# Paced loads, held-back q, a third x1 buffer, earlier taps of v and last chunks summed on chip, in an eight-core conv and attention kernel

**Trace summary.** One profiled execution on the slowest core, in us unless ns is written; L12 is line 12 of the kernel. 1 busy time (PEld: TensorE's weight loads), 2 busy tenths in 40 slices (PEclk: granted clock), 3 DMA queues, 4 the chain that ended last, 5 costly groups with the idle time before them and its releaser, 6 DMA issues.

```text
span 777.1 us, 15220 instructions; the slowest of 8 cores (766.4 to 777.1 us)
## 1 busy us (share of the span) xinstructions
PE 675.4 (87%) x4093; PEld 551.6 (71%) x4093; DVE 554.2 (71%) x820; ACT 505.2 (65%) x1197; POOL 243.3 (31%) x313
## 2 busy tenths in 40 slices
PE   0487999999779999999987999999999999999781
PEld 0476888888567887888766897888875555556451
DVE  4587899995056656665653357898888999999852
ACT  1285999998426566656654688888876665655441
POOL 3200000000004344443440336666661332323223
PEclk9878999999969999999998999999999999999896
DMA  6964666211336555656521111111210677777658
GB/s 165 266 149 100 152 164 159 65 56 56 121 97 202 179 176 172 182 171 183 159 102 54 55 56 55 56 56 55 55 56 0 81 98 99 94 106 98 92 77 113
DMA packets 44434, 86.08 MB, mean 111 GB/s; under 512 B 5432, under 2 KB 7232, under 8 KB 44352
## 3 DMA queue, kind: packets, MB, share of 16 engines
q1 hardware_dynamic: 32400, 60.18, 24.7%
q0 software_dynamic: 11520, 24.33, 22.2%
q10 hardware_dynamic: 432, 0.59, 0.2%
HBM read 43.41 MB, written 41.68 MB: 109 GB/s over the span
## 4 chain that ended last, share of the span: by engine, by line
PE 60%; DVE 13%; issue 11%; ACT 9%; DMA 3%; SPq 2%; DVEq 1%; ACTq 0%; POOL 0%; POOLq 0%
PE bank L812 7%; DVE ring L1427 6%; PE bank L795 4%; PE bank L621 4%; PE bank L695 4%; PE bank L682 4%; PE bank L660 4%; PE bank L662 4%; PE bank L780 4%; PE bank L802 4%; PE bank L689 3%; PE bank L623 3%; PE bank L622 3%; PE bank L834 3%; ACT ring L1019 2%
## 5 line engine op out<-in xcount | busy, mean ns | idle before, releaser
L1427 DVE SCALAR_TENSOR_TENSOR ring<-plane_a,taps,ring 128x1016 f32<-128x1016 f32 (+1 forms) x112 | 144.4, 1295 | 5.2
L1198 DVE SCALAR_TENSOR_TENSOR ring<-plane_a,taps,ring 128x1016 f32<-128x1016 f32 (+1 forms) x105 | 131.6, 1275 | 6.0 <-DVE ring L1198 0.9
L1517 POOL TENSOR_TENSOR ring_r<-ring,ring_r 128x512 fp32r<-128x512 f32 x31 | 39.5, 1275 | 199.6 <-ACT ring_r L996 199.6
L621 PE MATMUL bank<-ring_r,weights_high 128*128 128x512 f32 x160 | 84.5, 528 | 17.7 <-ACT ring L1002 15.8
L1406 DVE TENSOR_TENSOR ring<-ring,bank 128x260 f32<-128x260 f32 x128 | 46.0, 418 | 42.2 <-ACT ring L1052 37.9
L660 PE MATMUL bank<-ring,plane_a 128*128 128x128 f32 x256 | 54.0, 295 | 23.7 <-DVE ring L1214 20.9
L1565 POOL DMA_DIRECT2D out<-ring x31 | 27.0, 872 | 125.8 <-DVE ring L1480 105.2
L623 PE MATMUL bank<-ring_r,weights_high 128*128 128x512 f32 x160 | 63.5, 397 | 0.0
L622 PE MATMUL bank<-ring_r,weights_low 128*128 128x512 f32 x160 | 63.4, 396 | 0.0
L812 PE MATMUL bank<-ring,squares 128*128 128x260 f32 x256 | 62.9, 389 | 0.2 <-DVE ring L1406 0.2
L660 PEld LDWEIGHTS bank<-ring,plane_a 128*128 128x128 f32 x256 | 42.5, 209 | 24.5 <-issue 24.5
(11 more groups left out here) (163 smaller groups left out, 1768.4 us busy)
## 6 DMA issues: line engine op xcount, KB each, us to landing
out<-ring POOLq DMA_DIRECT2D x63, 256.0 KB, 5.4
q_scratch<-ring SPq DMA_DIRECT2D x32, 256.0 KB, 2.2
ring<-q_scratch SPq DMA_DIRECT2D x32, 256.0 KB, 2.8
ring<-in_x SPq DMA_DIRECT2D x32, 256.0 KB, 3.4
out<-ring SPq DMA_DIRECT2D x32, 256.0 KB, 2.5
v_scratch<-ring SPq DMA_DIRECT2D x32, 256.0 KB, 2.0
plane_a<-v_scratch SPq DMA_DIRECT2D x32, 256.0 KB, 2.6
plane_a<-in_x SPq DMA_DIRECT2D x14, 512.0 KB, 6.9
```

The lines of the kernel that those rows point to most:

```text
L621: mm(out, left[0], right[1], start=True, stop=False)
L1198: v.scalar_tensor_tensor(out=whole_of(parts(n), own[m]), in0=tap_rows(n, own[m]), scalar=taps0[:, own[m]:own[m] + 1], in1=whole_of(parts(n ...
L1427: v.scalar_tensor_tensor(out=held, in0=tap_rows(n, own[m]), scalar=taps1[:, own[m]:own[m] + 1], in1=held, op0=ALU.mult, op1=ALU.add).then_ ...
```

**Starting point.**

| before | |
|---|---|
| median of three runs | 778.5 us |
| the profiled execution's own time | 778.6 us |
| its span, slowest core (all cores 766.4 to 777.1) | 777.1 us |
| PE busy | 675.4 us (87%) |
| DVE busy | 554.2 us (71%) |
| ACT busy | 505.2 us (65%) |
| POOL busy | 243.3 us (31%) |
| DVE taps of v, one instruction (112 of them) | 1295 ns |
| 256 KB accumulated into the output, issue to landing | 5.4 us |
| 256 KB of x1 stored to the output, issue to landing | 2.5 us |
| x for one pair (512 KB), issue to landing | 6.9 us |

**Task.**

```python
# layer 0
e = depthwise3x3(x + position) + conv_b
xf = (e - mean_c(e)) * rsqrt(var_c(e) + 1e-5) * ln_g + ln_b
q, k, v = relu(xf @ q0), relu(xf @ k0), xf @ v0
context = k.T @ v                         # per head, over all 16384 pixels
out = (q @ context) / max(q . ksum, 1e-6)
x1 = out @ proj_w.T + proj_b + x
# layer 1
q, k, v = W_qkv x1
attn = softmax((q k.T) * scale_s)         # channels x channels, per head
out_s = W_proj_s (attn v + depthwise3x3(v))
s = W_ff2 gelu(W_ff1 x1)
out_f = W_proj_f irfft2(rfft2(x1) * rfft2(s))
result = x1 + out_s * sigmoid(W_gfs out_f + b_gfs) + out_f * sigmoid(W_gsf out_s + b_gsf)
```

**Change tried.**

- The loads of x: pieces beyond the second wait for the weights' issue, which waits for piece 1, and each from piece 4 on waits until an earlier piece has its position added. The second half of the first pair is placed after four of the first half's taps.
- q of chunks 25 to 31 is not made in stage 1's loop: their normalized input stays in seven separate slots, q of four chunks is made between the stages, q of the last three in the first turns of stage 2. `scale_shift` of these chunks waits for the conv of pair 14, whose seed slots they take.
- x1's high part has three buffers (two before), its low part two (three before).
- Six pairs of v are convolved in stage 3 (five before), at three taps in two turns there and 13 in five turns in stage 4 (4 in 3, and 11 in 4).
- For chunks 28 to 31 both gated parts are summed on DVE. Chunks 28 and 29 need one accumulating DMA each; for 30 and 31, x1 is read back, added on DVE, and the sum stored without accumulation.
- The small corner buffer of `pack` has its own memory.

The semaphore declarations are left out.

```diff
@@ -200,6 +200,7 @@
...
         mix = sb("mix", [128, 128])
+        corners = sb("corners", [128, 2, 2 * GROUP])
         bank = ctx.enter_context(nc.psum_tensor("bank", [128, 8, 512], F32))
@@ -242,7 +243,8 @@
...
         def seeds(n): return (32, 34)[n % 2]
-        def xf(t): return 18 + t % 2
+        first_held, early_held = 25, 4
+        def xf(t): return 18 + t % 2 if t < first_held else (32, 33, 29, 31, 15, 18, 19)[t - first_held]
         def k_t(t): return 20 + t % 2
         def parts(n): return (22, 24, 0, 2)[n % 4]
         def part(t): return parts(t // 2) + t % 2
@@ -254,9 +256,9 @@
         def gram_parts(t): return 0 + 2 * (t % 2)
         def out_low(t): return (5, 10)[t % 2]
         def out_high(t): return 6 + t % 2
-        def x1_high(t): return 18 + t % 2
+        def x1_high(t): return (18, 19, 15)[t % 3]
         def x1_out(t): return 20 + t % 2
-        def x1_low(t): return (15, 32, 33)[t % 3]
+        def x1_low(t): return 32 + t % 2
         def v_out(t): return (29, 34, 35)[t % 3]
         def out_t(t): return 24 + t % 2
         def gelu(t): return 30 + t % 2
@@ -272,7 +274,6 @@
         def prod(t, i): return 14 + 4 * (t % 2) + i
         def left(t): return 22 + t % 2
         def odd_part(t): return 24 + t % 2
-        def corner(t): return 30 + t % 2
         def convs_v(n): return (26, 28, 32, 34, 0, 2)[n % 6]
@@ -286,7 +287,9 @@
         def outf_low(t): return 30 + t % 2
         def gate_s(t): return 24 + t % 2
-        early_pairs, pair_slots = 5, 6
+        early_pairs, pair_slots = 6, 6
+        first_summed, first_whole = STEPS - 4, STEPS - 2
+        def x1_back(t): return t - first_whole
         def rows_of(image, t):
@@ -473,8 +479,8 @@
...
         conv_first = sem("conv_first")
-        x_in = [sem(f"x_in{i}") for i in range(PAIRS)]
-        placed = [sem(f"placed{i}") for i in range(PAIRS)]
+        x_in = [sem(f"x_in{i}") for i in range(8)]
+        placed = [sem(f"placed{i}") for i in range(8)]
         position_in = sem("position_in")
@@ -549,17 +555,20 @@
             def load_piece(n):
-                load_rows(piece_rows(n), x_in[n])
+                load_rows(piece_rows(n), x_in[n % len(x_in)])
...
             load_piece(1)
+            sp.wait_ge(x_in[1], 16)
             for i, name in enumerate(WEIGHTS):
...
             for n in range(2, pieces_ahead):
+                if n > 2:
+                    moved(sp, placed, n - 3)
                 load_piece(n)
             def load_q(t):
@@ -579,7 +588,7 @@
...
                     load_piece(t // 2 + pieces_ahead)
-                if t == STEPS - 4:
+                if t == first_held - 1:
                     for n in range(3):
@@ -594,8 +603,14 @@
...
-            skewed([(0, store_q)])
-            skewed([(0, after(3, load_q)), (5, store_x1), (2, after(3, load_x)), (7, store_v)])
+            def store_late_q(t):
...
+                if t < STEPS - first_held - early_held:
+                    store_q(first_held + early_held + t)
...
+            for t in range(first_held + early_held):
+                store_q(t)
+            skewed([(0, after(3, load_q)), (3, store_late_q), (5, store_x1), (2, after(3, load_x)), (7, store_v)])
@@ -609,6 +624,17 @@
             skewed([(0, load_v)])
+            done(sp, out_s_made, 2 * (PAIRS - 4) - 1)
+            for i in range(2):
+                sp.dma_start(flat(x1_back(first_whole + i)), image_rows(out, first_whole + i)).then_inc(x1_back_in[i], 16)
...
+            halves = [slice(0, CHUNK // 2), slice(CHUNK // 2, CHUNK)]
+            sp.wait_ge(summed, first_whole - first_summed + 1)
+            sp.dma_start(image_rows(out, first_whole), flat(gated_s(first_whole))).then_inc(whole_stored, 16)
+            for i, some in enumerate(halves):
+                sp.wait_ge(summed, first_whole - first_summed + 2 + i)
+                sp.dma_start(image_rows(out, STEPS - 1)[:, some], flat(gated_s(STEPS - 1))[:, some]).then_inc(whole_stored, 16)
+            sp.wait_ge(whole_stored, 48)
             for sems in (f_added, s_added):
@@ -697,18 +723,21 @@
             skewed([(2, last_two_at_once(turn_normed)), (0, center), (0, turn_weights), (0, prepare), (3, add_context), (2, last_two_at_once(make_k)),
-                    (2, before(STEPS - 2, make_q))])
-            make_q(STEPS - 2)
-            make_q(STEPS - 1)
...
+                    (2, before(first_held, make_q))])
+            make_q(first_held)
             pe.wait_ge(small_dve, 1)
             nc.tensor.transpose(bank[:, 6, 0:128], ctx_x[:, :], square("ident")).then_inc(small_pe, 1)
+            make_q(first_held + 1)
             pe.wait_ge(small_dve, 2)
             mm(bank[:, 6, 0:128], ctx_t[:, :], weight("v0"), start=True, stop=True).then_inc(small_pe, 1)
...
-            all_done(pe, q_done)
+            make_q(first_held + 2)
+            make_q(first_held + 3)
             pe.wait_ge(small_dve, 3)
...
+            def make_late_q(t):
...
+                if t < STEPS - first_held - early_held:
+                    make_q(first_held + early_held + t)
             def read_out(t):
@@ -751,6 +780,8 @@
...
                 done(pe, gelu_done, t, 1)
+                if t == 0:
+                    all_done(pe, q_done)
                 mm_split(bank[:, 5, :], (high("ff1"), low("ff1")), (rounded(x1_high(t)), rounded(x1_low(t)))
@@ -781,7 +812,7 @@
...
-            skewed([(0, read_out), (1, turn_out), (2, project), (3, turn_x1), (4, make_ff1), (4, add_gram), (5, make_s),
+            skewed([(0, read_out), (1, turn_out), (2, project), (0, make_late_q), (3, turn_x1), (4, make_ff1), (4, add_gram), (5, make_s),
                     (4, make_v)])
             def columns(t):
@@ -924,7 +955,7 @@
...
                     return
-                act.wait_ge(placed[n], 16)
+                moved(act, placed, n - 1)
                 pair_done(act, conv0, t, 2)
@@ -952,8 +983,13 @@
             def scale_shift(t):
                 done(act, normed, t)
-                done(act, k_made, t, 2)
-                done(act, q_made, t, 2)
+                if t < first_held:
+                    done(act, k_made, t, 2)
+                    done(act, q_made, t, 2)
+                else:
+                    done(act, k_made, first_held - 1)
+                    done(act, q_made, first_held - 1)
+                    pair_done(act, conv0, STEPS - 4)
                 op(flat(xf(t)), bank[:, turned_bank(t), :], ACT.Identity, bias=vector("ln_b"), scale=vector("ln_g")).then_inc(scaled, 1)
             def finish_k(t):
@@ -978,9 +1014,14 @@
             skewed([(9, scale_shift), (8, normalize), (7, square_up), (7, keep_weights), (2, make_seed),
-                    (9, finish_k), (9, before(STEPS - 2, finish_q))])
-            finish_q(STEPS - 2)
-            finish_q(STEPS - 1)
+                    (9, finish_k), (9, before(first_held, finish_q))])
+            for t in range(first_held, first_held + early_held):
+                finish_q(t)
...
+            def finish_late_q(t):
...
+                if t < STEPS - first_held - early_held:
+                    finish_q(first_held + early_held + t)
             def copy_out(t):
@@ -992,7 +1033,7 @@
             def round_x1(t):
                 done(act, x1_done, t)
-                done(act, v_made, t, 2)
+                done(act, v_made, t, 3)
                 op(rounded(x1_high(t)), flat(x1_out(t)), ACT.Copy).then_inc(x1_high_done, 1)
             def copy_v(t):
@@ -1022,9 +1063,11 @@
...
                 done(act, s_made, t, 2)
+                if t < 2:
+                    all_moved(act, q_stored)
                 op(flat(gelu(t)), bank[:, 5, :], ACT.Gelu).then_inc(gelu_done, 1)
-            skewed([(5, copy_v), (1, copy_out), (3, copy_x1_t), (4, make_gelu), (2, round_x1), (5, before_last(keep_s))])
+            skewed([(5, copy_v), (1, copy_out), (0, finish_late_q), (3, copy_x1_t), (4, make_gelu), (2, round_x1), (5, before_last(keep_s))])
             def exponents(t):
@@ -1076,13 +1119,14 @@
             def first_last_taps(t):
-                n, j = (t - 7) // 5, ACT_TAPS[1][0]
-                if (t - 7) % 5 < 2 and 0 <= n < early_pairs:
-                    half = (t - 7) % 5
+                j = ACT_TAPS[1][0]
+                for n in range(early_pairs):
+                    half = t - 6 - 14 * n // 3
                     if half == 0:
                         v_rows_in(n)
-                    ins = op(four(flat(convs_v(n) + half)), tap_half(2 * n + half, j), ACT.Copy, scale=taps1[:, j:j + 1])
-                    if half:
+                    if half in (0, 1):
+                        ins = op(four(flat(convs_v(n) + half)), tap_half(2 * n + half, j), ACT.Copy, scale=taps1[:, j:j + 1])
+                    if half == 1:
                         ins.then_inc(seeded_v, 1)
             def copy_out_s(t):
@@ -1120,7 +1164,7 @@
             def later_last_taps(t):
-                n = t // 2 + pair_slots
+                n = t // 2 + pair_slots + 1
```

(58 more changed lines are left out.)

**Estimate beforehand.** The prediction took PE to set stage 2 and fill stage 3, and DVE to fill stage 4. Terms 9 + 2 + 12 + 5 + 9 = 37 us took 778.5 to about 742, stated as 743; range 733 to 757 us.

**Effect.** New time over old: 0.9436, so faster.

The changed kernel takes 734.03 us (median of four runs, 733.45 to 734.76) and the kernel before 777.95 us beside it. The ratio is 0.9436, with a 95% interval of 0.942 to 0.9453. The prediction was 743 us. Runs in which one die of the chip was held at a lower clock are left out of all comparisons here.

A forecast was written before the change was run, and what follows sets the result against it.

The forecast's parts named there:

- 9 us at the head: First stage: DVE's conv chain starves for position rows; pacing the loads starts its first taps about 1.3 us earlier, 9 us.
- 2 for q: Last seven chunks of stage 1: about 1 us of PE and 0.6 us of ACT less each, less waits, net 2 us.
- 12 for stage 2: Stage 2, set by PE: a third x1_high buffer ends PE's 13.4 us wait for copy_v, say 12 us.
- 5 for the taps: Stages 3 and 4: seven taps of 1.29 us, 9 us, move into DVE's idle time in stage 3; net 5 us.
- 9 at the end: After PE's end: summing on chip and storing directly ends the span at 767.5 instead of 777.1 us, 9 us.
- the price of a turn, 0.52 us: Stage 2: PE's 13.4 us wait for copy_v, spread over 26 turns, is the saving per turn.
- pacing lets pieces 1 and 2 and their additions land ahead of the other six: Head of the first stage: early x pieces get position rows sooner, so DVE's first taps start about 1.3 us earlier net.
- the wait of `scale_shift`: Stage 1, chunk 25: ACT's scale_shift waits for DVE's conv of pair 14, about 3 us.
- PE at 55.90 of 60 us then limits stage 4: Stage 4: with seven taps moved out of DVE, PE's busy time becomes the limit; part of the net 5 us.
- The ways in which the time could have ended on the other side: scale_shift's wait, serial waits on placed pieces and denser stage 3 DVE work stall PE; near 784 us, slower 0.03.

**Why the prediction was right in its direction and short in its sizes.**

The prediction said 743 us (733 to 757) by a sum of five terms: 9 us at the head, 2 for q, 12 for stage 2, 5 for the taps, 9 at the end. The measured time, 734.0 us against 778.0, lies at the low edge of the range. One term failed, two were half of what they should have been, and the errors partly cancelled; that the sum still lay so near is in part luck. Its arithmetic has small slips: half a microsecond in 28 turns is 14 us and not 13, and no row gives more than 6.89 us of DVE's waiting at the head for the 9 us.

**The main cause is the third buffer for x1's high part.** The prediction saw the mechanism: ACT's rounding of x1 waited for PE's make_v (the product that makes v) of the same turn, with copy_v, which frees PE's bank, queued behind it, and PE waited for copy_v. Put alone into the kernel before, the buffer took it from 778.4 to 752.0 us; taken out of the changed kernel, it cost 24 us. The turn of stage 2, the time from one chunk to the next, is 5.97 us with two buffers and 5.24 us with three, in every combination. The step that was mis-sized is the price of a turn, 0.52 us. It was read from the idle time of PE's rows, 13.4 us in 26 waits. But that idle time is counted from the modelled end of the last matmul (302.66 + 0.60 us), while the next one could have started 0.36 us after the last group's start. The delay is the distance of the starts: 1.09 us against 0.36, which is 0.73 us a turn. Over 27 turns that is 20 us instead of the 12 forecast. In the kernel before, the three turns behind them also went from 14.2 to 11.0 us in all, and together that is what stage 2 shows: 23 us there (202.1 against 178.9 us), and 22 us between two and three buffers in the changed kernel (198.7 against 176.6). With the buffer alone the slowest core also came about 2 us nearer to the others, which makes most of the 26. The trace shows why the drawn end misleads: matmuls of 512 columns start 0.23 us apart (301.28 and 301.51 us) and are drawn 0.39 us long. The Trainium skill, in "TensorE: Matmul & The Clock Gate", section "Back-to-back issue gap", gives N / 2.4 + 2.5 ns for the gap between isolated warm matmuls, 216 ns for 512 columns, and 131 ns for a sustained stream. The trace is near the first and not the second.

**The head, 9 us forecast, gave about nothing.** The step that failed: "pacing lets pieces 1 and 2 and their additions land ahead of the other six". It did so for piece 1, the second load of x counted from 0 (its seed, the first tap on ACT, started 2.2 us earlier). Piece 2 took less time from its load's issue to its seed, 14.8 us instead of 20.0, but it stood behind the weights as before, and these now waited for piece 1: it was issued at 19.76 us instead of 15.29, had its position added from 27.96 us and was seeded at 34.57 us, against 35.28 before. Without the pacing the seed came at 34.53 us and the time did not change measurably. With that piece loaded ahead of the weights the seed came at 28.56 us, DVE's 8.6 us wait vanished, stage 2 began 6.5 us earlier on the median core, and the kernel took about 728 us, 10 us less than the changed kernel beside it. So the forecast's price of the wait was of the right size; the change did not remove it.

**q held back, 2 us forecast, is worth about 2.4 us, but for another reason, and the number is luck.** With q made in the loop again the kernel took 736.4 us; the intervals of the two times overlap a little, so it is the traces that carry this. The forecast looked for shorter turns at stage 1's end, less the wait of `scale_shift`. Both are in the trace: ACT waits 2.97 us for DVE at chunk 25, and turns of 4.01 us alternate with turns of 5.6 to 6.0 us where all were 4.87. They cancel, and the q products between the stages cost 1.6 us there. What pays is that PE works there: the granted clock stays at 1.00, where it was 0.50 from 215 to 225 us on the slowest core of the kernel before and again with q in the loop, and the first four turns of stage 2 take 3 us each there instead of 4. On six of the eight cores before, only two of these turns were slow; such cores gain nothing, and the gain is that of the slowest ones. The prediction did not look at the clock there. The Trainium skill, in "TensorE: Matmul & The Clock Gate", section "What's actually happening", says that a monitor of PE's activity switches its clock between 1.2 and 2.4 GHz; by that rule matmuls put into a gap also keep the clock up, and here the trace agrees (0.50 without them, 1.00 with them).

**The taps, 5 us forecast, are worth 11 us.** With five early pairs again the kernel took 745.4 us. Against the same chip's changed kernel it is 6.6 us by the slowest core and 11 us by the median one. The step that failed: "PE at 55.90 of 60 us then limits stage 4". That busy time counts matmuls up to their modelled ends, and the turns of that window took 5.4 us on average; PE can turn in 4.85 us. After the change it does so in the first ten turns, and there PE is the limit; in the later ones DVE still sets the pace up to its last tap. That tap ended 151 to 153 us into stage 4 before and 139 us after, 12 to 14 us earlier: 9 us for seven taps, 1.85 us of one turn's gate work that now comes behind it, and 2 to 3 us less of DVE's waits. Stage 3 and the boundary gave back 2.6 and 2.0 us; the boundary's part is three taps in a row ahead of the last `join_halves`, where there were two.

**The end, 9 us forecast, is worth 6 to 9 us.** From PE's last matmul to the end of the span it takes 8.1 us instead of 15.1. The forecast had 5.2 us for it; what DVE has left to do after PE takes 5.4 us and not 2.5. With the old ending restored the kernel took 6.2 us more on the same chip, and its median core 8.8 us more.

The ways in which the time could have ended on the other side were real but small: the wait of `scale_shift` was 3 us, and stage 3 with the denser taps took 2.6 us more. Behind the head neither PE, ACT nor DVE waits for a DMA after the change.

Partly open: why the slowest core lay 9 us above the median one before and 3.7 us above it after, about 5 of the 44 us. Some 3 of the 9 us are the clock's: the two slowest cores of the kernel before took 36.5 us for the last seven turns of stage 1, with a stretch at a granted clock of 0.50 in them, and 203.7 us for stage 2; the other six took 34.8 and 202.1 us. The changed kernel has no such pair of kinds at the start of stage 2. The rest, some 3 us earlier in stage 1 and about 1 us each in stages 3 and 4, stays open. It varies from execution to execution: when the changed kernel was timed again its slowest core lay 3.4 to 8.4 us above the median one, and the kernel took 738.8 us.

**What to carry to other kernels.**

A wait that an in-order engine takes early in its turn also delays what is queued behind it: price a buffer by the start-to-start distance on the engine that bounds the stage, with and without the wait, and not by the idle time in its rows. When loads are paced, list the queue's order up to the first load that is waited for: a load that stands behind fourteen others gains nothing from there being fewer after it. Between two stages, look at the granted clock on several cores before calling PE work there a cost: on one core the same work can save 3 us and on another nothing.

**What the runs showed of the hardware.**

- On the slowest core of the kernel before the granted clock fell to 0.50 where PE's work thinned out between the stages: between 211.1 and 215.3 us it had waited 0.89, 0.54 and 1.10 us for ACT and DVE. It cost 1 us in each of four turns; six other cores lost it in two turns. With q products put between these waits the clock was 1.00 there on all eight cores.
- In one execution cores 4 to 7 ran stage 4 at a granted clock of about 0.91, with PE drawn as busy in nearly all of it, and took 162 to 163 us; cores 0 to 3 ran at 0.99 to 1.00 and took 157 us. It was not the kernel's ending: a kernel with another ending, timed beside it, had 0.92 to 0.95 on the same cores, and the same kernel timed later took 156.8 to 157.2 us for the stage on every core. A stage that DVE limits hides such a clock: that other kernel's stage 4 took 169.1 to 171.9 us on the cores with the low clock and 168.9 to 172.2 us on the others.
- Adding position rows to a piece of x by an accumulating DMA of 512 KB took 6.6 us from issue to the seed's start at the head (27.96 to 34.57 us), and the piece's load had taken 8.2 us (19.76 to 27.96 us). Two such latencies in series are what a late piece costs. In the kernel before, where five more loads of x were issued right behind it, they were 10.3 and 9.7 us.
